# Decoder block of 64 items: key blocks written by ScalarE, second residual on GpSimd, fewer counting events, and a new order of the work

## The chip, the cores and the metric

One core of a Trainium2 chip runs the whole program. The metric is the device time of one execution in microseconds (us). The engines are TensorE (PE, matmuls), VectorE (DVE), ScalarE (ACT), GpSimd (POOL) and SyncE (SP, which issues DMAs).

## The reference, cut to what matters

There are 64 items of 128 tokens with 256 features. Each item passes three sublayers, each with a layer norm in front and a residual behind.

```python
x = x + attn(layernorm(x))               # 16 heads; 34 sampled keys give a measure per token and head;
                                         # only the top 34 tokens of a head attend, the rest get mean(v)
x = x + xattn(layernorm(x), ctx, ctx)    # q, k, v = relu(. @ W.T); softmax(q k / 4) v
x = x + ffn(layernorm(x))                # 8 experts of three layers, top 2 by a softmax gate
```

In `attn`, K = x W_k + b_k and Q likewise. The measure is `M = QKs.max(-1) - QKs.mean(-1)` over the sampled keys, and `top_k(M, 34)` chooses the tokens.

## The kernel before, in words

The kernel has two parts. The first handles the 64 items one after the other in a software pipeline. The second runs the experts over the tokens, which the first part has scattered by expert into a DRAM table (`dispatched`), tile by tile.

**The item pipeline.** A loop of 72 steps is written out at build time; `u` is the step. In step u, item u is loaded and normed and gets its queries and values; item u-1 gets its keys and its sampled scores (tA); item u-2 gets its attention scores and exp ("b" is the self-attention); item u-3 its output and the projections of the cross-attention (tC; "d" is the cross-attention); item u-4 the scores of "d"; item u-5 its exp, output and second residual (tG). Every second step works on a pair of items: an odd step runs the top-k search (`topk`: five rounds of max and match_replace on VectorE), an even one runs the gate (`gate`) and scatters the token rows with four indirect DMAs on GpSimd (`dispatch`). `par` is the parity of u.

**What sets the order.** Each engine has one queue of instructions, in the order in which its `step` function calls the pieces (the lists of `if on(...)` at the end of each `step`). Between engines there are only semaphores: `ge(engine, name, v)` waits until semaphore `name` has reached v, and `.then_inc` counts it up when an instruction has finished. `alone(engine)` puts an instruction that only counts up the semaphore `passed` between a wait and the operation behind it, so that the wait stands in front of the operation and not at it.

**Shared PSUM.** The four banks `sc` hold in turn: scores of "b" (VectorE takes the row maximum, `row_max`, L786), transposed scores of "d" (`scores_T`, L1149 and L1152; ScalarE takes exp, L530), scores of "d", transposed scores of "b", and the sampled scores (L1234; VectorE reduces them to the measure `mtok`, L921 and L924). Each writer waits until the reader in front of it is done. The maximum of a row goes from VectorE to GpSimd, which splits it into three bf16 parts (`max_parts`, L440 to L447), to TensorE, which turns it (`turn_max`, L1138), to ScalarE, and then as one more matmul into the transposed scores. `m0`, `m1` and `m2` are further banks, shared in the same way.

**Key blocks.** Two heads share a strip of 32 partitions, so the scores need the keys twice, each copy with the other head's rows set to zero (`kbd`, by the mask `hpair`). ScalarE copies the projected keys and their bias from PSUM into `kT` (L587; `xkT` for "d", L618), and GpSimd multiplies `kT` with the mask into `kbd` (`blocks`, L385) and into `ksbd` for the 35 sampled columns (`sampled_blocks`, L429).

**Residuals.** `after_b` (VectorE, L949) adds the self-attention's output to x; GpSimd has added the output bias before (`residual`, L401). `after_d` (VectorE) scales the cross-attention's output into `xatt` (L966) and adds it to x (L970). Each sum goes through bn_stats and bn_aggr (`moments` L803, `gather` L808), then through four small operations on GpSimd (`rstd`, L374 to L380), then through a ScalarE activation with scale and bias (L553).

Of the kernel before, what the change touches and what calls it, by code (L numbers as in the profile page):

```python
# [10 lines left out]
UM = U + 1  # L11
# [15 lines left out]
def decoder_block(nc, x, ctx, wq, bq, wk, bk, wv, bv, wo, bo, sidx, xwqT, xwkT, xwvT,  # L27
# [7 lines left out]
    with st:  # L35
# [49 lines left out]
        kT = sb("kT", [128, NC, L + UM])  # L85
        qT = {"b": sb("qT", [128, 2, NC, L]), "d": sb("xqT", [128, 2, NC, L])}

        kbd = {"b": sb("kbd", [128, 2, NC, 2, L]), "d": sb("xkbd", [128, 2, NC, 2, L])}
        vh = {"b": sb("vh", [128, 3, H, HS]), "d": sb("xvh", [128, 2, H, HS])}
        mean_v = sb("mean_v", [128, 2, D])  # L90
        ksbd = sb("ksbd", [128, NC, 2, UM])
# [21 lines left out]
        cT, xkT = sb("cT", [128, NC, L]), sb("xkT", [128, NC, L])  # L113
# [235 lines left out]
        def _(pool):  # L349
# [32 lines left out]
            def blocks(k, src, name, t, p):  # L382
                ge(pool, f"{name}_kT", t + 1)
                ge(pool, f"{k}_scoresT", t - 1)
                pool.tensor_tensor(kbd[k][:, p, :, :, :],  # L385
                                   src.unsqueeze(2).to_broadcast([128, NC, 2, L]),
                                   hpair[:, :].unsqueeze(1).unsqueeze(3).to_broadcast([128, NC, 2, L]),
                                   ALU.mult).then_inc(s(f"{k}_keys"), 1)

            pool.wait_ge(s("const_in"), 16 * CONST)  # L390

            def step(u, i, par):
                if is_int(u) and u == 3:
                    pool.wait_ge(s("late_in"), 16 * LATE)
                tA, tC, pC = u - 1, u - 3, parity(par, 3)
# [19 lines left out]
                def counts():  # L415
# [3 lines left out]
                    alone(pool)  # L419
# [6 lines left out]
                def sampled_blocks():  # L426
                    ge(pool, "a_kT", tA + 1)
                    ge(pool, "a_scored", tA)
                    pool.tensor_tensor(ksbd[:, :, :, :],  # L429
                                       kT[:, :, L:L + UM].unsqueeze(2).to_broadcast([128, NC, 2, UM]),  # L430
                                       hpair[:, :].unsqueeze(1).unsqueeze(3).to_broadcast([128, NC, 2, UM]),
                                       ALU.mult).then_inc(s("a_ksbd"), 1)

                def max_parts(k, t):
# [4 lines left out]
                    alone(pool)  # L439
# [4 lines left out]
                    alone(pool)  # L444
# [4 lines left out]
                def dispatch():  # L449
# [3 lines left out]
                    alone(pool)  # L453
# [4 lines left out]

                if on(u - 2):
                    max_parts("b", u - 2)  # L460
                if on(tC):
                    unselected()
                if on(u):
                    rstd(agl, rsl, "l", u)
                if on(tA):
                    sampled_blocks()
                if on(tC):
                    residual()
                if gate:
                    counts()  # L470
                if on(tA):
                    blocks("b", kT[:, :, 0:L], "a", tA, parity(par, 1))
                if on(u - 4):
                    max_parts("d", u - 4)
                if on(tC):
                    rstd(agc, rsc, "c", tC)
                if on(tC):
                    blocks("d", xkT[:, :, :], "e", tC, pC)
# [37 lines left out]
        def _(act):  # L516
# [8 lines left out]
            act.wait_ge(s("pool_const"), 1)  # L525

# [16 lines left out]
            def step(u, i, par):  # L543
# [138 lines left out]
                if on(tC):  # L682
                    ctx_T()
# [838 lines left out]
```

## Time and profile before

| quantity | value |
|---|---|
| time, median of 3 runs | 1801.52 us (1796.77 to 1802.16) |
| the profiled execution | 1799.71 us, its span 1797.9 us |
| busy over the span | PE 1626.4 us (90%), DVE 1117.1 (62%), ACT 901.9 (50%), POOL 909.0 (51%) |
| busy from 600 to 700 us | PE 91.87, DVE 72.85, ACT 54.61, POOL 53.57 |
| busy from 700 to 800 us | PE 94.49, DVE 71.73, ACT 56.27, POOL 52.85 |
| item part | to about 1300 us; it drains until about 1370 |
| expert tiles | about 1380 us to the end |
| granted clock of TensorE | 0.977 on average; 1.00 from 600 to 800 us |
| first residual's addition on GpSimd (L401, 128x256) | 725 ns, mean of 20 from 600 to 1000 us |

The span runs from the first to the last instruction of one profiled execution. Busy times are unions of an engine's instructions. A wait is idle time of an engine in front of an instruction, put down to what released it.

### The profile page before, as it was taken

Reading aid. Unit: us, or ns where it says so; the run is one execution under the profiler, and the core shown is the slowest. Engines: PE = TensorE matmul, PEld = TensorE weight load, DVE = VectorE, ACT = ScalarE, POOL = GpSimd, SP = SyncE. Lnnn points to the kernel's source line nnn. Section 1 sums busy time; section 2 is a strip of 40 time slices with the busy share of each in tenths; the row PEclk is TensorE's granted clock in tenths of the full one; section 3 lists DMA queues with packets and bytes.
Section 4 is the critical chain, followed back from the end, with each engine's and each line's share of the span. In section 5 each row is a group of like instructions: output and inputs, shape, how many; then the busy total and the mean of one; then the engine's idle time right before and its main releaser. Section 6 shows DMA issues by size and latency. Waiting matters only on the chain. (4 is left out here: it accounts for less than half of the span.)

```text
span 1797.9 us, 58903 instructions
## 1 busy us (share of the span) xinstructions
PE 1626.4 (90%) x20037; PEld 1374.3 (76%) x20038; DVE 1117.1 (62%) x3122; ACT 901.9 (50%) x1989; POOL 909.0 (51%) x1986
## 2 busy tenths in 40 slices
PE   4799999999999999999999999999863999999997
PEld 3677777777777777777777777777752888888886
DVE  1566777777777777777777777777643444444443
ACT  2355555555555555555555555555431444444443
POOL 2345555555555455555555455555432465555555
PEclk9999999999999999999999999999985999999999
DMA  2001111111111111011111111111034466555553
GB/s 80 17 20 32 38 35 32 32 38 38 41 32 32 38 35 31 32 38 47 32 33 36 34 34 32 36 38 40 23 122 171 79 98 95 89 91 91 95 90 54
DMA packets 73185, 94.30 MB, mean 52 GB/s; under 512 B 13168, under 2 KB 57456, under 8 KB 72944
## 3 DMA queue, kind: packets, MB, share of 16 engines
q0 software_dynamic: 26592, 34.18, 11.1%
q1 hardware_dynamic: 44704, 55.96, 10.7%
q8 instruction: 153, 2.51, 0.6%
q10 hardware_dynamic: 1648, 0.94, 0.2%
q14 instruction: 88, 0.72, 0.1%
HBM read 46.05 MB, written 46.81 MB: 52 GB/s over the span
## 5 line engine op out<-in xcount | busy, mean ns | idle before, releaser
L530 ACT ACTIVATE prT<-sc 128x1024 f32<-128x1024 f32 x128 | 124.1, 1021 | 121.3 <-PE sc L1152 121.3
L506 POOL DMA_INDIRECT out<-kbd,dest x72 | 112.4, 1561 | 111.3 <-DVE kbd L1109 70.7
L786 DVE TENSOR_REDUCE mx<-sc 128x16 f32<-128x2048 f32 x64 | 145.7, 2277 | 33.1 <-PE sc L1132 32.9
L456 POOL DMA_INDIRECT dispatched<-xrow,slot x128 | 127.5, 996 | 75.4 <-DVE slot L892 40.1
L786 DVE TENSOR_REDUCE xmx<-sc 128x16 f32<-128x2048 f32 x64 | 146.7, 2291 | 29.9 <-PE sc L1132 29.9
L530 ACT ACTIVATE xprT<-sc 128x1024 f32<-128x1024 f32 x128 | 124.1, 1021 | 67.0 <-PE sc L1152 61.9
L506 POOL DMA_INDIRECT out<-xkbd,dest x70 | 109.1, 1559 | 87.0 <-issue 51.4
L1470 PE MATMUL bank<-xall,xvh 128*128 x568 | 134.3, 379 | 1.0 <-issue 1.0
L1458 PE MATMUL sc<-vh,w 128*128 128x256 f32 x568 | 134.4, 379 | 0.2 <-DVE vh L1082 0.2
L1470 PEld LDWEIGHTS bank<-xall,xvh 128*128 128x128 f32 x568 | 107.8, 190 | 16.0 <-issue 1.4
L1458 PEld LDWEIGHTS sc<-vh,w 128*128 128x128 f32 x568 | 102.5, 190 | 11.5 <-issue 0.4
L1149 PE MATMUL sc<-xqT,xkbd 32*128 32x128 f32 x2048 | 98.6, 307 | 13.0 <-DVE mx L786 12.9
L1149 PEld LDWEIGHTS sc<-xqT,xkbd 32*128 32x128 f32 x2048 | 87.4, 190 | 26.9 <-issue 26.5
L1149 PEld LDWEIGHTS sc<-qT,kbd 32*128 32x128 f32 x2048 | 80.9, 185 | 21.1 <-issue 21.1
L735 ACT ACTIVATE w<-xall 128x1024 f32 x71 | 75.0, 1057 | 42.2 <-issue 29.6
L1149 PE MATMUL sc<-qT,kbd 32*128 32x128 f32 x2048 | 96.1, 303 | 0.0
L1093 DVE TENSOR_SCALAR xvh<-sc,xall 128x256 f32<-128x256 f32 x71 | 34.4, 484 | 94.1 <-PE sc L1458 94.1
L949 DVE TENSOR_TENSOR xall<-bank,xall 128x256 f32<-128x256 f32 x64 | 27.2, 424 | 98.3 <-PE bank L1303 98.3
L1223 PE MATMUL bank<-xnT,wkv_s 128*128 128x163 f32 x512 | 86.2, 311 | 1.2 <-ACT qT L579 1.2
L1439 PE MATMUL sc<-prT,w 128*128 128x256 f32 x284 | 85.5, 383 | 0.6 <-ACT xprT L720 0.6
L1439 PE MATMUL sc<-xprT,w 128*128 128x256 f32 x284 | 85.4, 383 | 0.0
L440 POOL CAST mxp<-mx 128x16 bf16<-128x16 f32 x64 | 12.9, 201 | 134.8 <-DVE mx L786 125.7
(225 smaller groups left out, 4449.6 us busy)
## 6 DMA issues: line engine op xcount, KB each, us to landing
prT<-dispatched SPq DMA_DIRECT2D x36, 265.0 KB, 2.7
xprT<-dispatched SPq DMA_DIRECT2D x35, 265.0 KB, 2.7
xall<-in_x SPq DMA_DIRECT2D x64, 128.0 KB, 2.2
cin<-in_ctx SPq DMA_DIRECT2D x64, 128.0 KB, 2.1
out<-xall SPq DMA_DIRECT2D x64, 128.0 KB, 1.7
xall<-in_experts SPq DMA_DIRECT2D x8, 770.0 KB, 12.8
dispatched<-padrow SPq DMA_DIRECT2D x9, 265.0 KB, 3.1
dispatched<-xrow,slot POOLq DMA_INDIRECT x128
```

What stands on the lines that cost most here:

```text
L456: pool.indirect_dma_start(rows_d, bass.IndirectOffsetOnAxis(ap=slot[:, j % 2, b, k:k + 1], axis=0), xrow[:, j % 2, b, :], None).then_inc(s ...
L506: pool.indirect_dma_start(out.rearrange("b p n -> (b p) n"), bass.IndirectOffsetOnAxis(ap=dest[:, q, sub:sub + 1], axis=0), y[q][:, sub, : ...
L530: act.activation(prT[k][:, 8 * half:8 * half + 8, :], sc[:, 1024 * half:1024 * half + 1024].rearrange("p (h l) -> p h l", h=H // 2), ACT.E ...
L735: act.activation(w12[:, q % 2, :], wt[:, bass.ds(e, 1), 0:2 * WL].rearrange("p a n -> p (a n)"), ACT.Copy) .then_inc(s("w_chosen"), 1)
L786: dve.reduce_max(mx[k][:, :, :], sc[:, :].rearrange("p (r j l) -> p r j l", r=4, j=4), AX, negate=True)\
L949: dve.tensor_tensor(tile(tC), m1[:, 0:D], tile(tC), ALU.add).then_inc(s("c_x1"), 1)
L1093: dve.tensor_scalar(h2[:, 1, :], bank[3][:, 0:TR], wt[:, bass.ds(e, 1), 3 * WL + NC + 1], 0.0, ALU.add, ALU.max)\
L1149: mm(sc[:, 512 * r + L * j:512 * r + L * j + L], kbd[k][strip(r), p, j // 2, j % 2, :], qT[k][strip(r), p, j // 2, :], start=True, stop=False)
L1223: last = mm(m0[:, c * (L + UM):(c + 1) * (L + UM)], wkv_s[:, k, c * 128:(c + 1) * 128], xnT[:, k, :], start=(k == 0), stop=(k == NC - 1))
L1439: last = mm(bank[c][:, 0:TR], weights(q, 0, k, c), x3T[k], start=(k == 0), stop=(k == NC - 1))
L1458: last = mm(bank[2 + c][:, 0:TR], weights(q, 1, k, c), h1[:, k, :], start=(k == 0), stop=(k == NC - 1))
L1470: last = mm(bank[4 + hf][:, t * D:(t + 1) * D], h2[:, k, rows], last_weights(e, k), start=(k == 0), stop=(k == NC - 1))
```

## The change

- **Key blocks on ScalarE.** `kT`, `xkT` and `ksbd` are gone, and so are GpSimd's `blocks` and `sampled_blocks`. ScalarE reads the projected keys in PSUM once for each masked copy, with the mask as scale (`hpair[:, e]`), and for "b" the masked bias as bias (`bk_e`): four activations for "b" in place of two, two for "d" in place of one. The sampled columns become the last 35 of each block of `kbd["b"]`, which grows to 163 columns.
- **Second residual on GpSimd** (`second_residual`), between `xatt` and the moments. VectorE keeps the scaling.
- **Events taken out.** `alone` is gone from GpSimd's `counts`, `max_parts` and `dispatch`, and from VectorE's top-k rounds, `moments`, `gather` and `gate_choice`. It stays on SyncE, on TensorE and in the expert part.
- **A new order** of the pieces on all four engines. On TensorE: the projection of keys ahead of `max_b`; `out_b` and `turn_rows` behind `scores_T("b")` and `turn_od`; the sampled scores ahead of values and queries; `turn_xn2` last.

No transfer is added, removed or moved on SyncE; `dispatch` stays last in its step on GpSimd.

```diff
-        kT = sb("kT", [128, NC, L + UM])
...
-        kbd = {"b": sb("kbd", [128, 2, NC, 2, L]), "d": sb("xkbd", [128, 2, NC, 2, L])}
+        kbd = {"b": sb("kbd", [128, 2, NC, 2, L + UM]), "d": sb("xkbd", [128, 2, NC, 2, L])}
...
-        ksbd = sb("ksbd", [128, NC, 2, UM])
+        bk_e = sb("bk_e", [128, NC, 2])
...
-        cT, xkT = sb("cT", [128, NC, L]), sb("xkT", [128, NC, L])
+        cT = sb("cT", [128, NC, L])
...
-            def blocks(k, src, name, t, p):
-                ge(pool, f"{name}_kT", t + 1)
-                ge(pool, f"{k}_scoresT", t - 1)
-                pool.tensor_tensor(kbd[k][:, p, :, :, :],
-                                   src.unsqueeze(2).to_broadcast([128, NC, 2, L]),
-                                   hpair[:, :].unsqueeze(1).unsqueeze(3).to_broadcast([128, NC, 2, L]),
-                                   ALU.mult).then_inc(s(f"{k}_keys"), 1)
...
-                    alone(pool)
                     pool.tensor_copy(before[:, 0, :], chosen[:, :]).then_inc(s("f_before0"), 1)
...
-                def sampled_blocks():
-                    ge(pool, "a_kT", tA + 1)
-                    ge(pool, "a_scored", tA)
-                    pool.tensor_tensor(ksbd[:, :, :, :],
-                                       kT[:, :, L:L + UM].unsqueeze(2).to_broadcast([128, NC, 2, UM]),
-                                       hpair[:, :].unsqueeze(1).unsqueeze(3).to_broadcast([128, NC, 2, UM]),
-                                       ALU.mult).then_inc(s("a_ksbd"), 1)
+                def second_residual():
+                    ge(pool, "g_scaled", tG + 1)
+                    pool.tensor_tensor(xall[:, tG, :], xatt[:, :], xall[:, tG, :], ALU.add).then_inc(s("g_x2"), 1)
...
-                    alone(pool)
                     pool.tensor_copy(part[0], mx[k][:, :, :]).then_inc(s(f"{k}_parts"), 1)
...
-                    alone(pool)
                     pool.tensor_copy(part[1], mxr[k][:, :, :]).then_inc(s(f"{k}_parts"), 1)
...
-                    alone(pool)
                     for b in range(2):
...
+                if on(u):
+                    rstd(agl, rsl, "l", u)
                 if on(u - 2):
                     max_parts("b", u - 2)
-                if on(tC):
-                    unselected()
-                if on(u):
-                    rstd(agl, rsl, "l", u)
-                if on(tA):
-                    sampled_blocks()
-                if on(tC):
-                    residual()
                 if gate:
                     counts()
-                if on(tA):
-                    blocks("b", kT[:, :, 0:L], "a", tA, parity(par, 1))
+                if on(tC):
+                    unselected()
                 if on(u - 4):
                     max_parts("d", u - 4)
                 if on(tC):
+                    residual()
+                if on(tG):
+                    second_residual()
+                if on(tC):
                     rstd(agc, rsc, "c", tC)
-                if on(tC):
-                    blocks("d", xkT[:, :, :], "e", tC, pC)
                 if on(u - 5):
                     rstd(agf, rsf, "f", u - 5)
                 if gate:
...
+            act.wait_ge(s("samp_ready"), 1)
...
                 def keys_b():
                     ge(act, "a_projK", tA + 1)
-                    ge(act, "b_keys", tA)
+                    ge(act, "b_scoresT", tA - 1)
                     for c in range(NC):
-                        last = act.activation(kT[:, c, :], m0[:, c * (L + UM):(c + 1) * (L + UM)], ACT.Identity,
-                                              bias=bk_s[:, c:c + 1])
-                    last.then_inc(s("a_kT"), 1)
+                        for e in range(2):
+                            act.activation(kbd["b"][:, pA, c, e, :], m0[:, c * (L + UM):(c + 1) * (L + UM)], ACT.Identity,
+                                           bias=bk_e[:, c, e:e + 1], scale=hpair[:, e:e + 1]).then_inc(s("b_keys"), 1)
...
                 def keys_values_d():
                     ge(act, "e_projected", tC + 1)
-                    ge(act, "d_keys", tC)
-                    act.activation(xkT[:, :, :], two(m2), ACT.Relu).then_inc(s("e_kT"), 1)
+                    ge(act, "d_scoresT", tC - 1)
+                    for e in range(2):
+                        act.activation(kbd["d"][:, pC, :, e, :], two(m2), ACT.Relu, scale=hpair[:, e:e + 1])\
+                            .then_inc(s("d_keys"), 1)
                     ge(act, "d_pv", tC - 1)
                     act.activation(vh["d"][:, pC, :, 0:DH], m2[:, 256:512].rearrange("p (h d) -> p h d", h=H),
                                    ACT.Relu).then_inc(s("d_values"), 1)
...
+                if gate:
+                    gate_exp()
                 if on(u - 6):
                     gate_rows_T()
-                if gate:
-                    gate_exp()
                 if on(tG):
                     exp("d", tG, 0)
                 if on(tG):
...
+                if on(tG):
+                    copy_o("d", tG, "g")
                 if on(tA):
                     mean()
-                if on(tG):
-                    copy_o("d", tG, "g")
                 if on(tC):
                     keys_values_d()
-                if on(u):
-                    xn_T()
                 if on(u - 2):
                     exp("b", u - 2, 0)
                 if on(u - 2):
                     exp("b", u - 2, 1)
+                if on(u):
+                    xn_T()
                 if on(tC):
                     xn2_rows()
                 if topk:
                     measure_T()
+                if gated:
+                    logits()
+                if on(tC):
+                    xn2_T()
+                if on(u - 4):
+                    max_d_T()
                 if on(u):
                     queries_b()
-                if gated:
-                    logits()
                 if on(tG):
                     gate_rows()
-                if on(u - 4):
-                    max_d_T()
-                if on(tC):
-                    xn2_T()
...
+            for e in range(2):
+                dve.tensor_scalar(bk_e[:, :, e], bk_s[:, :], hpair[:, e:e + 1], None, ALU.mult)
...
             def top_max(j, r):
                 ge(dve, "k_mT", j + 1)
                 ge(dve, "k_taken", j * 5 + r, ANY)
-                alone(dve)
                 dve.max(top8[:, :], mT[r % 2][:, :]).then_inc(s("k_max"), 1)
 
             def top_taken(j, r):
                 ge(dve, "k_max", j * 5 + r + 1, ANY)
-                alone(dve)
                 dve.match_replace(mT[(r + 1) % 2][:, :], top8[:, :], mT[r % 2][:, :], GONE).then_inc(s("k_taken"), 1)
 
             def moments(src, stt, name):
-                alone(dve)
                 dve.bn_stats(stt[:, :], src).then_inc(s(f"{name}_stats"), 1)
 
             def gather(stt, ag, name, t):
                 ge(dve, f"{name}_stats", t + 1)
-                alone(dve)
                 dve.bn_aggr(ag[:, :], stt[:, :]).then_inc(s(f"{name}_aggr"), 1)
...
+                    ge(dve, "g_x2", tG)
                     dve.tensor_tensor(heads(xatt[:, :]), O[:, :, 0:DH],
                                       xrden[:, :].unsqueeze(2).to_broadcast([128, H, DH]), ALU.mult)\
                         .then_inc(s("g_scaled"), 1)
-                    ge(dve, "g_scaled", tG + 1)
-                    dve.tensor_tensor(tile(tG), xatt[:, :], tile(tG), ALU.add).then_inc(s("g_x2"), 1)
...
+                if on(u):
+                    x_moments()
                 if topk:
                     top_max(j, 0)
                 if topk:
@@ -987,46 +966,44 @@
                     top_taken(j, 1)
                 if topk:
                     top_max(j, 2)
+                if gate:
+                    gate_shift()
                 if topk:
                     top_taken(j, 2)
                 if topk:
                     top_max(j, 3)
+                if gate:
+                    gate_probs()
                 if topk:
                     top_taken(j, 3)
                 if topk:
                     top_max(j, 4)
-                if gate:
-                    gate_shift()
                 if topk:
                     selected()
                 if gate:
-                    gate_probs()
-                if on(u):
-                    x_moments()
+                    gate_choice()
                 if topk:
                     selection()
                 if gate:
-                    gate_choice()
+                    gate_marks()
                 if on(tC):
                     context_b()
                 if on(u - 4):
                     row_max("d", u - 4)
-                if gate:
-                    gate_marks()
+                if on(tG):
+                    after_d()
                 if on(tC):
                     after_b()
+                if on(tG):
+                    out_moments()
                 if gate:
                     gate_places()
-                if on(tG):
-                    after_d()
-                if on(tG):
-                    out_moments()
                 if on(tA):
                     sampled()
+                if gate:
+                    gate_slots()
                 if on(u):
                     values_b()
-                if gate:
-                    gate_slots()
...
             def scores(k, t, p):
                 ge(pe, f"{k}_queries", t + 1)
-                ge(pe, f"{k}_keys", t + 1)
+                if k == "b":
+                    ge(pe, "b_keys", 4 * t + 4, 4 * B)
+                else:
+                    ge(pe, "d_keys", 2 * t + 2, 2 * B)
                 ge(pe, f"{k}_probs", 2 * t, 2 * B)
...
-                                  kbd[k][strip(r), p, c, :, :].rearrange("p e l -> p (e l)"), start=True, stop=True)
+                                  kbd[k][strip(r), p, c, :, 0:L], start=True, stop=True)
...
                 def turn_rows():
                     ge(pe, "l_xn", u + 1)
-                    ge(pe, "a_kT", u)
+                    ge(pe, "b_keys", 4 * u, 4 * B)
...
                 def sampled_scores():
-                    ge(pe, "a_ksbd", tA + 1)
...
-                                      ksbd[strip(r), c, :, :].rearrange("p e u -> p (e u)"), start=True, stop=True)
+                                      kbd["b"][strip(r), pA, c, :, L:L + UM], start=True, stop=True)
...
                 def ready_m2():
-                    ge(pe, "e_kT", tC + 1)
+                    ge(pe, "d_keys", 2 * tC + 2, 2 * B)
...
+                if on(tA):
+                    project_keys()
                 if on(u - 2):
                     max_b()
-                if on(tA):
-                    project_keys()
...
-                if on(u):
-                    turn_rows()
-                if on(tC):
-                    out_b()
                 if on(u - 2):
                     scores_T("b", u - 2, par)
                 if on(tG):
                     turn_od()
+                if on(tC):
+                    out_b()
+                if on(u):
+                    turn_rows()
                 if gate:
                     places()
+                if on(tA):
+                    sampled_scores()
                 if on(u):
                     values_queries()
-                if on(tA):
-                    sampled_scores()
-                if on(tC):
-                    turn_xn2()
                 if measured:
                     turn_measure()
                 if gated:
                     logits()
                 if on(u - 4):
                     max_d()
+                if on(tC):
+                    turn_xn2()
```

## Rows read from the trace of the kernel before

**Rows 1.** Waits of TensorE, 600 to 1000 us: total, times, longest.
```profile
PE bank L1348 <- DVE mtok L924: 8.0, 10, 1.1
```

**Rows 2.** Timeline of TensorE: start, duration, line, what, [idle before].
```profile
806.54 1.15 PE L1132 MATMUL sc<-kbd,qT 32*128 32x256 f32 x16
...
810.59 0.50 PE L1149 MATMUL sc<-xqT,xkbd 32*128 32x128 f32 x8 [0.42 <-DVE mx L786]
...
814.08 0.22 PE L1138 MATMUL bank<-ident_h,mxp 128*128 128x128 bf16 x1 [1.35 <-POOL mxp L447]
...
821.64 0.50 PE L1149 MATMUL sc<-qT,kbd 32*128 32x128 f32 x8
...
823.62 1.03 PE L1212 MATMUL bank<-wkv_s,xnT 128*128 128x256 f32 x4
...
826.08 0.44 PE L1177 MATMUL bank<-eye,xn 128*128 128x128 f32 x2
...
827.51 1.15 PE L1132 MATMUL sc<-kbd,qT 32*128 32x256 f32 x16
...
831.15 0.50 PE L1149 MATMUL sc<-xqT,xkbd 32*128 32x128 f32 x8
...
833.19 1.33 PE L1223 MATMUL bank<-xnT,wkv_s 128*128 128x163 f32 x8
...
835.46 1.15 PE L1132 MATMUL sc<-xkbd,xqT 32*128 32x256 f32 x16
...
839.00 0.72 PE L1205 MATMUL bank<-eye,xn 128*128 128x163 f32 x4
...
840.51 0.50 PE L1149 MATMUL sc<-qT,kbd 32*128 32x128 f32 x8
...
846.73 1.15 PE L1132 MATMUL sc<-kbd,qT 32*128 32x256 f32 x16
```

**Rows 3.** VectorE: timeline, then a group (busy, mean ns), 600 to 1000 us.
```profile
800.43 0.42 DVE L949 TENSOR_TENSOR xall<-bank,xall 128x256 f32<-128x256 f32 x1 [1.29 <-PE bank L1303]
801.01 0.43 DVE L803 BATCH_NORM_STATS2 stc<-xall 128x6 f32<-128x256 f32 x1 [0.16 <-DVE xall L949]
...
805.15 0.69 DVE L921 TENSOR_REDUCE smax<-sc 128x16 f32<-128x544 f32 x1
805.87 0.17 DVE L924 TENSOR_TENSOR mtok<-smax,sc 128x16 f32<-128x16 f32 x1
...
808.18 2.26 DVE L786 TENSOR_REDUCE mx<-sc 128x16 f32<-128x2048 f32 x1
...
828.72 2.29 DVE L786 TENSOR_REDUCE mx<-sc 128x16 f32<-128x2048 f32 x1 [1.02 <-PE sc L1132]
...
L970 DVE TENSOR_TENSOR xall<-xatt,xall 128x256 f32<-128x256 f32 x20 | 19.6, 979 | 0.7
...
1329.12 0.42 DVE L970 TENSOR_TENSOR xall<-xatt,xall 128x256 f32<-128x256 f32 x1
```

**Rows 4.** ScalarE: timeline, and two groups of 600 to 1000 us.
```profile
823.25 1.94 ACT L530 ACTIVATE prT<-sc 128x1024 f32<-128x1024 f32 x2 [1.92 <-PE sc L1152]
...
L587 ACT ACTIVATE kT<-bank,bk_s 128x163 f32<-128x163 f32 x40 | 13.3, 381 | 0.0
L553 ACT ACTIVATE xn<-xall,rsl 128x256 f32<-128x256 f32 x20 | 12.0, 600 | 20.4 <-POOL rsl L380 20.4
```

**Rows 5.** Timeline of GpSimd, steady part and drain.
```profile
807.88 1.07 POOL L456 DMA_INDIRECT dispatched<-xrow,slot  x1 [1.37 <-DVE slot L892]
...
812.76 0.21 POOL L440 CAST mxp<-mx 128x16 bf16<-128x16 f32 x1
...
1330.61 0.21 POOL L374 TENSOR_TENSOR rsf<-agf,epsc 128x1 f32<-128x1 f32 x1
...
1332.48 1.07 POOL L456 DMA_INDIRECT dispatched<-xrow,slot  x1 [0.68 <-issue]
```

More of the change, by code:

```diff
@@ L394, in step @@
                     pool.wait_ge(s("late_in"), 16 * LATE)
-                tA, tC, pC = u - 1, u - 3, parity(par, 3)
+                tC, pC, tG = u - 3, parity(par, 3), u - 5
                 j = i - 4
@@ L457, in dispatch @@
                                                     xrow[:, j % 2, b, :], None).then_inc(s("dispatched"), 16)
+                if on(u):
+                    rstd(agl, rsl, "l", u)
                 if on(u - 2):
                     max_parts("b", u - 2)
+                if gate:
+                    counts()
                 if on(tC):
                     unselected()
-                if on(u):
-                    rstd(agl, rsl, "l", u)
-                if on(tA):
-                    sampled_blocks()
-                if on(tC):
-                    residual()
-                if gate:
-                    counts()
-                if on(tA):
-                    blocks("b", kT[:, :, 0:L], "a", tA, parity(par, 1))
                 if on(u - 4):
@@ L851, in gate_choice @@
                     ge(dve, "f_top", jF + 1)
-                    alone(dve)
                     for b in range(2):
@@ L903, in selected @@
                     ge(dve, "k_top2", j + 1)
-                    alone(dve)
                     dve.match_replace(mT[1][:, :], top2[:, :], mT[0][:, :], GONE).then_inc(s("k_taken"), 1)
@@ L1013, in step @@
                     row_max("d", u - 4)
-                if gate:
-                    gate_marks()
+                if on(tG):
+                    after_d()
                 if on(tC):
                     after_b()
+                if on(tG):
+                    out_moments()
                 if gate:
                     gate_places()
-                if on(tG):
-                    after_d()
-                if on(tG):
-                    out_moments()
                 if on(tA):
                     sampled()
+                if gate:
+                    gate_slots()
                 if on(u):
                     values_b()
-                if gate:
-                    gate_slots()
             run_bodies(dve, step)
@@ L1148, in scores_T @@
                     for r in range(4):
-                        mm(sc[:, 512 * r + L * j:512 * r + L * j + L], kbd[k][strip(r), p, j // 2, j % 2, :],
+                        mm(sc[:, 512 * r + L * j:512 * r + L * j + L], kbd[k][strip(r), p, j // 2, j % 2, 0:L],
                            qT[k][strip(r), p, j // 2, :], start=True, stop=False)
@@ L1227, in sampled_scores @@
                 def sampled_scores():
-                    ge(pe, "a_ksbd", tA + 1)
+                    ge(pe, "b_keys", 4 * u, 4 * B)
                     ge(pe, "b_queries", tA + 1)
@@ L1239, in ahead_m2 @@
                     ge(pe, "d_mxT", u - 4)
-                    ge(pe, "e_kT", tC)
+                    ge(pe, "d_keys", 2 * tC, 2 * B)
                     ge(pe, "d_values", tC)
@@ L1331, in ready_m2 @@
                 def ready_m2():
-                    ge(pe, "e_kT", tC + 1)
+                    ge(pe, "d_keys", 2 * tC + 2, 2 * B)
                     ge(pe, "d_values", tC + 1)
```

## The prediction

> **What bounds the kernel now.** I read the page first, then the table of busy time by stretch, the waits of TensorE, and last the four engines' timelines over one pair of steps. The page's slices show two parts: 64 items up to about 1300 us, then, after a drain, the expert tiles. The change touches only the first part; the tiles' key buffer keeps its contiguous slice, and their waits stay. In the item part TensorE is busy over 90% of the time and every other engine under 75%, so only what TensorE waits for counts. Its waits between 600 and 1000 us are three, each once in two steps: the measure of the items, which comes late by 0.80 [rows 1], the turn of the maxima of "b" (814.08), and the transposed scores of "d" behind the row maximum (810.59) [rows 2]. The timeline repeats every two steps: `scores("b")` starts at 806.54, 827.51 and 846.73 [rows 2], so an odd step (the top-k one) takes 20.97 us, an even one (the gate) 19.22, a pair 40.19. Of that 1.35 + 0.80 + 0.42 = 2.57 us are waits. The rest is TensorE's own work, which the change keeps matmul for matmul. So at best 2.57 us a pair can go, about 80 us over some 31 full pairs; the question is which waits remain under the new order.
>
> **New order on TensorE.** With S the start of `scores("b")` and T that of `scores_T("b")`, the spacing of the starts [rows 2] gives the lengths: S to `scores_T("d")` 3.64; that, the turn of o and `max_b` 2.04; the projection of keys 1.3; from `scores("d")` to the turn of rows 3.54; turn of rows and `out_b` together 1.51; `scores_T("b")` and `turn_od` 1.98; values, queries and sampled scores together 2.46.
>
> *Row maximum of "d".* It needs 1.21 from the start of the matmuls to its own start and 2.29 for itself [rows 3], and 0.15 to reach TensorE (810.44 to 810.59, [rows 2, 3]): 3.65. It was covered by 3.54 + 1.51; the 1.51 now comes behind `scores_T("b")`, so 0.11 of wait is new in each step: 0.22 a pair.
>
> *Exp of "b".* ScalarE starts it 1.61 after T and needs 1.94 [rows 4]; with some 0.1 to be seen, 3.65. The sampled scores, which reuse the same banks, come now at 1.98 + 1.51 = 3.49: 0.16 of wait a step, 0.32 a pair.
>
> *Measure.* The sampled scores now stand ahead of values and queries, and TensorE wants the measure at about T + 3.65 + 2.46 = T + 6.1. VectorE starts x1 at T + 3.05 (end of `out_b`). From there to the end of the measure the old timeline took 5.6 us (800.43 to 806.04, [rows 3]), but in that stood 1.85 of other things: reciprocal and scaling of "d", now ahead of x1 (0.75), the residual (0.92, and its gap), and a wait for places. What is left is 2.7 to 2.9, plus 0.15: ready at about T + 5.9 to 6.1. The 0.80 goes, with little slack.
>
> *Events taken away.* Behind a counting event an operation starts 0.16 after the one it depends on (x1 to its moments), without one 0.03 (smax to mtok) [rows 3]. In front of an odd step's row maximum of "b" stand two or three of these; with x_moments now ahead of the top-k rounds (0.7 us of work that used to follow them), the 0.35 saved lets the maximum start at S + 1.2 instead of S + 1.64. The 0.42 then goes nearly to zero. If the events gave nothing, the maximum would start near S + 1.8 and the wait be 0.6: those are the bounds.
>
> **Work moved between engines.** *ScalarE* writes key blocks itself. A key activation with one pointer operand takes 381 ns; one with two, on a wider tile read from SBUF, 600 [rows 4]. So each new one costs between 0.38 and 0.60: four for two in "b" adds 0.76 to 1.64 us, two for one in "d" 0.38 to 0.82; I take 1.4 in all, since the key tile is narrower and in PSUM. The Trainium skill (ScalarE: Activation LUTs, What ACT_TABLE_LOAD costs) puts each pointer operand at about 93 ns, by which the addition would be an estimated 1.3. It is hidden: ScalarE is about 55% busy, it has finished keys of "b" by S + 11 at the latest and is wanted next for the context at S + 11; the "d" blocks and values end 1.2 after the projection, and exp of "b" cannot start before 1.61 after T. Without that cover it would cost its 1.4 a step. In return sampled scores and `scores` no longer wait for a GpSimd pass over the keys.
>
> *GpSimd* loses 2.5 us of block passes and gains the second residual, by the first one's 725 ns (the table above). On VectorE that addition took 979 ns in the steady part, but 0.42 where GpSimd was idle (1329.12) [rows 3]: both its inputs lie in SBUF, and it stood behind the key pass of GpSimd. So scaled o to x2 takes as long as before with hand-overs (some 1.0), but VectorE is free meanwhile for x1. Other two-SBUF-input operations of VectorE can be held for 0.7 instead of 1.0; I put this at nothing.
>
> *What stays late.* In an odd step GpSimd comes out of four scatter DMAs and only then looks at the maxima of "b". It now does `rstd` first. Even step: c's moments are ready at T + 4.2 (x1's start, 0.42, 0.43 and 0.18 with short gaps); S, the next step's start, is T + 6.1 and 0.75 for the measure, the maxima of "d" and xn2, T + 6.85. From the start of a `rstd` to the first scatter 1332.48 - 1330.61 = 1.87 passed, 0.68 of it in front of the scatter [rows 5]: a `rstd` is 1.19. Two of them bring GpSimd to T + 6.55, the slots being ready by then, and 0.68 later the first scatter starts; the four take 812.76 - 807.88 = 4.88 [rows 5]: S + 5.3. `rstd` of the new item: S + 6.5; the parts of the maxima took 1.32 until TensorE [rows 2, 5], less 0.11 for an event: S + 7.7. TensorE is there at 3.65 + 2.04 + 1.3 = S + 7.0. So 0.7 of the old 1.35 stays, although the projection was moved ahead. Bounds: nothing, if the scatters start where the slots are ready early, and 1.35.
>
> **Sum.** New waits a pair: 0.22 + 0.32 + 0.7, and 0.1 for places behind x1: 1.34 against 2.57, so 1.23 less. Times 31 pairs: 38 us. Filling and draining, where the same chains stand open, give 3 more. The profiled execution took 1799.7 us (its span 1797.9 and 1.8 around it), 0.1% under the median of the runs; 1799.7 - 41 = 1759, which I also take for the median.
>
> **Rivals.**
> - *The removed events save nothing.* Then the odd step's maximum waits 0.6, the measure 0.1, and the parts, TensorE arriving later, 0.4; with 0.22, 0.32 and 0.1 that is 1.75, 0.8 less a pair: 1773. For it: the operations behind an event are short, and the gap may move elsewhere. Against: 0.16 and 0.03 in the same chain. The Trainium skill (VectorE: DVE Perf Modes, The DRAIN you can't avoid) says that semaphores between chained operations cost nothing extra; by it this rival would hold, but the row with 0.16 speaks against taking it for events counted apart.
> - *All waits go but the two thin covers.* The scatters start on the slots, and the projection covers the rest: 2.0 less a pair, 62 us and 5 at the ends: 1733.
> - *The row maximum of "d" starts late*, and the change is slower. Before, 5.05 us lay over it, so VectorE could be 1.4 late for nothing; now every microsecond is TensorE's. In front of it stands the context of "b", behind the unselected mean, which GpSimd makes after the maxima and the counts. In an even step I have the context done at S + 8.3, the maximum wanted at S + 9.2; in an odd one 10.0 and 10.2. From 0.6 more a step the gain is gone; at 1.0 a step the pair is 0.8 longer, 25 us: 1825. The odd step's margin of 0.2 speaks for it; that the selection is turned no later than before against it.
> - *Nothing changes:* new hand-overs between VectorE and GpSimd eat what was won; about 1800.
>
> **How the numbers follow.** My forecast 0.55 (its own range 1743 to 1772), events without effect 0.15, all waits gone 0.15, no change 0.05, slower 0.10. A difference of 0.3% (5 us) is about what the measurement can tell. Faster 0.85, same 0.05, slower 0.10. Range 1728 to 1786: the low end is the 1733 case with a little more at the ends, the high end the second with 0.4 lost a pair.
>
> **What would show it.** Right: a pair of 38.9 to 39.0 us; no wait for the measure; `scores_T("d")` waiting under 0.1; 0.1 before `scores_T("b")` and 0.16 before the sampled scores in each step; in odd steps about 0.7 at the turned maxima, behind the scatters; dependent VectorE operations 0.04 apart; key activations of 0.45 to 0.5. TensorE over 96% busy. Wrong: a new wait before `scores_T("b")` of over 0.5, exp of "b" starting later than 1.6 after T, or the measure still waited for.

## The result, and the profile after

The changed kernel takes 1747.05 us (median of 4 runs, 1746.02 to 1748.11) against 1801.22 before. The ratio is 0.9704, 95% interval 0.9687 to 0.9721: 54 us less, where 42 were forecast, and inside the range of 1728 to 1786. The profiled execution has a span of 1744.2 us. Its page:

```profile
span 1744.2 us, 58197 instructions
PE 1623.0 (93%) x20037; PEld 1368.6 (78%) x20038; DVE 1038.2 (60%) x3060; ACT 1007.3 (58%) x2181; POOL 802.8 (46%) x1858
```

VectorE and GpSimd are down by 79 and 106 us against the table of before, ScalarE is up by 105. TensorE's busy time has hardly moved, its share has.

Waits of TensorE between 600 and 1000 us: total, times, longest.

```profile
PE bank L1118 <- POOL mxp L431: 4.1, 9, 0.6
PE sc L1129 <- DVE mx L770: 3.7, 10, 0.7
PE sc L1214 <- ACT prT L510: 2.2, 10, 0.2
```

The measure [rows 1] is no longer waited for. The turned maxima still are (4.1 us in ten pairs, 13.5 before), and so are the transposed scores of "d" (3.7 against 4.1). The exp of "b" is new.

Timeline of TensorE over the stretch that [rows 2] show of before:

```profile
798.64 1.15 PE L1112 MATMUL sc<-xkbd,xqT 32*128 32x256 f32 x16
...
802.29 0.50 PE L1129 MATMUL sc<-qT,kbd 32*128 32x128 f32 x8
...
806.14 0.68 PE L1214 MATMUL sc<-kbd,qT 32*128 32x70 f32 x16
806.75 1.13 PE L1192 MATMUL bank<-wkv_s,xnT 128*128 128x256 f32 x4
...
808.61 0.27 PE L1328 MATMUL bank<-eye,mtok 128*32 128x128 f32 x1
808.71 0.22 PE L1118 MATMUL bank<-ident_h,xmxp 128*128 128x128 bf16 x1
808.77 0.39 PE L1157 MATMUL bank<-eye,xn 128*128 128x128 f32 x2
809.09 1.15 PE L1112 MATMUL sc<-kbd,qT 32*128 32x256 f32 x16
...
813.06 0.50 PE L1129 MATMUL sc<-xqT,xkbd 32*128 32x128 f32 x8 [0.33 <-DVE mx L770]
...
815.04 1.28 PE L1203 MATMUL bank<-xnT,wkv_s 128*128 128x163 f32 x8
816.88 0.22 PE L1118 MATMUL bank<-ident_h,mxp 128*128 128x128 bf16 x1 [0.56 <-POOL mxp L431]
...
825.71 0.68 PE L1214 MATMUL sc<-kbd,qT 32*128 32x70 f32 x16 [0.22 <-ACT prT L510]
...
828.18 0.96 PE L1321 MATMUL bank<-gw_s,x3p 128*128 128x8 f32 x8
...
829.36 1.15 PE L1112 MATMUL sc<-kbd,qT 32*128 32x256 f32 x16
...
840.91 0.50 PE L1129 MATMUL sc<-qT,kbd 32*128 32x128 f32 x8
```

`scores("b")` starts at 809.09 and 829.36: an odd step of 20.27 us. From `scores_T("b")` at 802.29 to the same place at 840.91 a pair took 38.62; over the ten pairs it is mostly 38.50, against 40.2 before. The 1.7 us less, over 32 pairs, is the 54. The whole gain lies in the item part: from the first `scores("b")` to the last it took 1257.5 us before (31.6 to 1289.1) and 1202.7 after (30.15 to 1232.9).

VectorE, ScalarE and GpSimd in that stretch, and ScalarE's two new groups (mean ns behind the busy time), beside [rows 3 to 5]:

```profile
799.85 2.29 DVE L770 TENSOR_REDUCE xmx<-sc 128x16 f32<-128x2048 f32 x1 [0.97 <-PE sc L1112]
...
805.34 0.42 DVE L927 TENSOR_TENSOR xall<-bank,xall 128x256 f32<-128x256 f32 x1
805.79 0.43 DVE L784 BATCH_NORM_STATS2 stc<-xall 128x6 f32<-128x256 f32 x1
...
808.80 0.42 DVE L876 TENSOR_TENSOR vh<-bank,bv_s 128x256 f32<-128x256 f32 x1 [0.25 <-PE bank L1195]
...
810.65 2.26 DVE L770 TENSOR_REDUCE mx<-sc 128x16 f32<-128x2048 f32 x1
...
819.49 2.29 DVE L770 TENSOR_REDUCE xmx<-sc 128x16 f32<-128x2048 f32 x1 [0.24 <-PE sc L1112]
```

```profile
803.89 1.94 ACT L510 ACTIVATE prT<-sc 128x1024 f32<-128x1024 f32 x2 [0.39 <-PE sc L1132]
...
L568 ACT ACTIVATE kbd<-bank,bk_e,hpair 128x163 f32<-128x163 f32 x84 | 34.1, 497 | 0.0
L599 ACT ACTIVATE xkbd<-bank,hpair 128x256 f32<-128x256 f32 x42 | 17.6, 471 | 11.0 <-PE bank L1276 11.0
```

```profile
805.26 0.73 POOL L418 TENSOR_TENSOR xall<-xatt,xall 128x256 f32<-128x256 f32 x1 [1.31 <-DVE xatt L945]
...
808.84 0.19 POOL L379 TENSOR_TENSOR rsf<-rsf 128x1 f32<-128x1 f32 x1
809.62 1.07 POOL L439 DMA_INDIRECT dispatched<-xrow,slot  x1 [0.59 <-issue]
...
813.55 0.96 POOL L439 DMA_INDIRECT dispatched<-xrow,slot  x1 [0.31 <-issue]
814.53 0.20 POOL L373 TENSOR_TENSOR rsl<-agl,epsc 128x1 f32<-128x1 f32 x1
...
815.66 0.20 POOL L425 CAST mxp<-mx 128x16 bf16<-128x16 f32 x1
```

x1 ends at 805.76 and its moments start at 805.79, 0.03 later, where it was 0.16. VectorE waits 0.25 in front of the copy of the values at 808.80 and only then starts the new item's moments and the top-k rounds, so the row maximum of "b" begins at 810.65, which is S + 1.56 (S is the start of `scores("b")`, T that of `scores_T("b")`, as in the prediction). What it waits for are not the values themselves: their matmuls (L1192) started at 806.75 and end by 807.9. `values_queries` counts its semaphore up once, behind the queries (L1195), which end at 808.8. Signalling the values by themselves was not tried. GpSimd finishes the four scatters at 814.5, does `rstd` until 815.7 and only then looks at maxima that have been ready since 812.91.

### The profile page after: what moved, and what is told of

It reads as the page before. It is cut to its first block, busy times and chain, and to the rows that moved or that the text cites. A ratio compares the mean times of both kernels' runs of the same rounds, so it can differ in the third digit from the quotient of the medians.

```text
span 1744.2 us, 58197 instructions
## 1 busy us (share of the span) xinstructions
PE 1623.0 (93%) x20037; PEld 1368.6 (78%) x20038; DVE 1038.2 (60%) x3060; ACT 1007.3 (58%) x2181; POOL 802.8 (46%) x1858
## 4 chain that ended last, share of the span: by engine, by line
PE 74%; POOL 13%; issue 6%; DVE 4%; ACT 1%; DMA 1%; SPq 0%; POOLq 0%; ACTq 0%; DVEq 0%
PE sc L1129 7%; PE sc L1419 7%; PE sc L1438 7%; PE bank L1450 7%; POOL dispatched L439 6%; PE bank L1157 6%; PE sc L1112 6%; PE bank L1151 6%; PE bank L1164 5%; PE bank L1276 3%; PE bank L1283 3%; PE bank L1192 2%; PE bank L1203 2%; PE bank L1195 2%; PE bank L1409 2%
## 5 line engine op out<-in xcount | busy, mean ns | idle before, releaser
L425 POOL CAST xmxp<-xmx 128x16 bf16<-128x16 f32 x64 | 12.7, 198 | 246.2 <-DVE xmx L770 246.2
L942 DVE RECIPROCAL xrden<-bank 128x16 f32<-128x16 f32 x64 | 16.5, 257 | 149.9 <-PE bank L1157 149.9
L568 ACT ACTIVATE kbd<-bank,bk_e,hpair 128x163 f32<-128x163 f32 x256 | 103.8, 497 | 0.0
L1129 PEld LDWEIGHTS sc<-qT,kbd 32*128 32x128 f32 x2048 | 85.4, 187 | 21.6 <-issue 21.2
L533 ACT ACTIVATE xn<-xall,rsc 128x256 f32<-128x256 f32 x64 | 38.4, 600 | 102.0 <-POOL rsc L379 102.0
L418 POOL TENSOR_TENSOR xall<-xatt,xall 128x256 f32<-128x256 f32 x64 | 46.6, 728 | 87.3 <-DVE xatt L945 87.3
```

The costliest lines, as they stand in the source:

```text
L568: act.activation(kbd["b"][:, pA, c, e, :], m0[:, c * (L + UM):(c + 1) * (L + UM)], ACT.Identity, bias=bk_e[:, c, e:e + 1], scale=hpair[:, ...
L1129: mm(sc[:, 512 * r + L * j:512 * r + L * j + L], kbd[k][strip(r), p, j // 2, j % 2, 0:L], qT[k][strip(r), p, j // 2, :], start=True, stop= ...
```

## The experiments

Twelve kernels ran, four at a time, each set beside the kernel before on its own chip. The ratios are to that kernel, with 95% intervals. The medians of the kernel before were 1798.2, 1799.3 and 1800.3 us in the three sets and 1801.2 beside the changed kernel, so a difference in us taken between two sets is uncertain by up to 3 us.

### One part alone on the kernel before

**Key blocks on ScalarE.**

```diff
-    blocks("b", kT[:, :, 0:L], "a", tA, parity(par, 1))    # GpSimd; likewise sampled_blocks and "d"
+    for e in range(2):                                      # ScalarE, in keys_b; likewise for "d"
+        act.activation(kbd["b"][:, pA, c, e, :], m0[...], ACT.Identity, bias=bk_e[:, c, e:e + 1], scale=hpair[:, e:e + 1])
```

> The kernel before with the key blocks written by ScalarE as its only change (old order, events kept, residual on VectorE). My theory: GpSimd's key pass was what held VectorE's second residual, so that addition falls from 979 ns to about 0.42 us, the measure comes 0.5 earlier and its wait shrinks from 0.8 to 0.25 a pair; the other two waits stay. About 17 us less: 1784. Rival: ScalarE's 1.4 us more a step is not hidden in the old order; then no gain, 1800 or more.

1807.4 us, ratio 1.0047 (1.0023 to 1.0070): slower. Its waits of TensorE, VectorE's residual as a group, and a piece of the timelines of VectorE and GpSimd in an even step:

```profile
PE bank L1123 <- POOL mxp L430: 13.3, 10, 1.4
PE bank L1333 <- DVE mtok L906: 6.9, 10, 0.7
PE sc L1134 <- DVE mx L768: 4.4, 10, 0.8
PE bank L1162 <- DVE ctxv L926: 3.5, 10, 0.7
```

```profile
L952 DVE TENSOR_TENSOR xall<-xatt,xall 128x256 f32<-128x256 f32 x20 | 8.5, 425 | 0.7
...
806.38 0.59 DVE L918 TENSOR_TENSOR wsel<-rden,sel 128x16 f32<-128x16 f32 x1
```

```profile
806.21 0.73 POOL L392 TENSOR_TENSOR xall<-xall,bo_s 128x256 f32<-128x256 f32 x1
```

The first half of the theory held: the residual takes 425 ns instead of 979 [rows 3], as GpSimd's key pass is gone. The gain did not follow. The measure is still waited for by 0.69 a pair, because its floor is TensorE's own order: between the sampled scores and the turned measure stands only the turn of xn2, and VectorE needs longer than that for the measure. The other 0.35 a pair is new, in front of the turned context. GpSimd's first residual, which used to stand behind the pass for the sampled keys, now runs while VectorE wants `wsel`, an operation with two inputs in SBUF, and holds it for 0.59 us instead of 0.17. The rival's mechanism was not seen in the even step, where ScalarE was idle ahead of the context; that it costs something in the odd step is not excluded.

**Second residual on GpSimd.**

```diff
-    dve.tensor_tensor(tile(tG), xatt[:, :], tile(tG), ALU.add).then_inc(s("g_x2"), 1)
+    pool.tensor_tensor(xall[:, tG, :], xatt[:, :], xall[:, tG, :], ALU.add).then_inc(s("g_x2"), 1)
```

> The kernel before with the second residual on GpSimd (behind rstd of c, ahead of the key pass of d) as its only change. My theory: the chain from the scaled output to its moments stays about as long, since GpSimd is in its rstd until then; 0.3 a pair at most, 1790 to 1800. Rival: freeing VectorE of 1 us a step is itself the gain; then 20 us or more.

1794.7 us, ratio 0.9978 (0.9968 to 0.9987): as expected. The measure's wait is 6.9 us in ten pairs, the same floor.

**Events taken out.**

```diff
     ge(dve, f"{name}_stats", t + 1)
-    alone(dve)
     dve.bn_aggr(ag[:, :], stt[:, :]).then_inc(s(f"{name}_aggr"), 1)    # and likewise at the other places
```

> The kernel before with the counting events taken out of GpSimd and VectorE as its only change. My theory: each dependent operation starts 0.11 earlier; the wait of scores_T of d (0.42) goes, the measure comes 0.25 earlier, but TensorE then waits longer for the maxima of b, which are bound by the scatters: about 0.45 a pair less, 1786. Rival (events cost nothing): 1800.

1782.7 us, ratio 0.9916 (0.9896 to 0.9936). All waits of TensorE in the 400 us:

```profile
PE bank L1128 <- POOL mxp L444: 14.7, 10, 1.5
PE bank L1338 <- DVE mtok L914: 6.9, 10, 0.7
```

The wait of `scores_T("d")` is gone, the measure is at its floor, and the turned maxima are waited for a little longer (14.7 against 13.5). Events cost time.

**The new order.** The four lists are those of the changed kernel, with the key passes put into GpSimd's.

> The kernel before with the new order as its only change: key passes on GpSimd (sampled block and block of b behind the unselected mean, block of d behind rstd of c), residual on VectorE, events kept. My theory: the order needs the other parts. GpSimd comes to the scatters 1 us later because of the key pass of d, VectorE is later by the residual and the events; waits of 2.6 to 3.1 a pair, 1800 to 1815. Rival: the order carries the gain by itself, about 1755.

1794.5 us, ratio 0.9979 (0.9969 to 0.9989). The order by itself gives almost nothing:

```profile
PE sc L1149 <- DVE mx L786: 12.4, 10, 1.6
PE bank L1138 <- POOL mxp L447: 8.8, 10, 0.9
PE bank L1321 <- DVE xall L949: 2.8, 10, 0.3
PE sc L1234 <- ACT prT L530: 2.3, 10, 0.3
```

Together 2.6 a pair, as expected, but the kernel is 5 us under the range I gave. The measure's wait is gone, and in its place `scores_T("d")` waits 1.24 a pair. The parts alone come to +9, -4, -15 and -4 us, a sum of -14; together they give -54.

### One part taken back from the changed kernel

**The old order** on all four engines, everything else as changed.

> The changed kernel with the old order on all four engines (key blocks on ScalarE, residual on GpSimd behind rstd of c, no events). My theory: the measure's wait and that of scores_T of d go, that for the turned maxima of b stays at 1.35 or more, since the projection of keys no longer stands ahead of it; waits of about 1.6 a pair, 1769. Rival (the order is all): 1795 or more, as key blocks alone cost time in the old order.

1787.4 us, ratio 0.9939 (0.9922 to 0.9956). The other three parts are worth 12 us in the old order, not 31:

```profile
PE bank L1118 <- POOL mxp L431: 14.4, 10, 1.5
PE bank L1328 <- DVE mtok L902: 7.5, 11, 0.7
```

The measure is at its floor of 0.7 again, although VectorE is now idle in front of it, until the sampled scores come:

```profile
600.59 0.72 DVE L899 TENSOR_REDUCE smax<-sc 128x16 f32<-128x544 f32 x1 [0.21 <-PE sc L1214]
```

No earlier VectorE can remove that wait. I had not seen that floor.

**Events back.**

> The changed kernel with all counting events put back. My theory: the tight chains of the new order (x1 to the measure; top-k rounds ahead of the row maximum of b) are 0.35 longer each, 0.6 a pair, 1767. Rival (events cost nothing): 1747.

1765.4 us, ratio 0.9813 (0.9796 to 0.9829), 18 us above the changed kernel. `scores_T("d")` waits 7.7 us in ten pairs instead of 3.7. The rival is out.

**Residual back on VectorE.**

> The changed kernel with the second residual on VectorE again, straight behind the scaling. My theory: x1 comes 0.3 later, and with it places and the normed x2 in even steps; the measure has slack: 0.2 to 0.4 a pair, 1753 to 1760. Rival (it only freed an idle engine): 1747.

1754.3 us, ratio 0.9748 (0.9732 to 0.9765), 7 us above. TensorE waits 2.8 us in ten pairs for x1 in front of places, as worked out.

**Key passes back on GpSimd.**

> The changed kernel with the key passes back on GpSimd (sampled block and block of b behind the unselected mean, block of d behind rstd of c); new order, residual on GpSimd and no events stay. My theory: the pass of d delays rstd of f and so the scatters by 1.04 us in even steps, and the turned maxima of odd steps with them; some 1.0 a pair, 1775 to 1785. Rival: the key passes are off the path, as the run with key blocks alone on the kernel before suggests (slower by 0.5%): 1747 or less.

1772.4 us, ratio 0.9848 (0.9826 to 0.9870), 25 us above:

```profile
PE bank L1133 <- POOL mxp L448: 10.2, 10, 1.3
PE sc L1144 <- DVE mx L788: 7.6, 10, 1.0
```

The turned maxima cost 1.02 a pair instead of 0.41 and the row maximum 0.76 instead of 0.37. The same part costs 9 us in the old order and is worth 25 in the new.

**Projection of keys behind the turned maxima again.**

```diff
-                if on(tA):
-                    project_keys()
                 if on(u - 2):
                     max_b()
+                if on(tA):
+                    project_keys()
```

> The changed kernel with the projection of keys behind the turned maxima of b again, as its only change. My theory: in odd steps TensorE reaches max_b 1.1 to 1.25 us earlier for nothing and waits that much more; 35 us more, 1782. Rival: the place of the projection is indifferent: 1747.

1788.7 us, ratio 0.9944 (0.9927 to 0.9960), 42 above in the median. The wait for the turned maxima is 16.7 us in eleven odd steps and the pair takes 39.65, 1.15 more, which makes 37 us over 32 pairs. The profiled execution is the fastest of the four (1781.2, 35 above that of the changed kernel), and the longer pairs cover that whole difference. The other three took 1788 to 1792; two of these had a mean granted clock of 0.970 and 0.971 instead of 0.978, and what makes up their rest was not looked into. This one swap carries most of the order's gain.

### What still binds

**Maxima ahead of rstd** on GpSimd.

```diff
-                if on(u):
-                    rstd(agl, rsl, "l", u)
                 if on(u - 2):
                     max_parts("b", u - 2)
+                if on(u):
+                    rstd(agl, rsl, "l", u)
```

> The changed kernel with GpSimd splitting the maxima of b ahead of rstd of the new item. My theory: behind the scatters the parts are ready 1.1 us earlier, the wait for the turned maxima (0.5 a pair) goes, and rstd has 1 us of slack before ScalarE wants it: 15 us less, 1732. Rival: something behind it is as late as the maxima (the selection, or the context before the row maximum of d), so that the wait only moves: 1747.

1732.1 us, ratio 0.9623 (0.9606 to 0.9641): 15 under the changed kernel. The wait for the turned maxima is gone.

**Row maximum of "b" ahead of x_moments** in odd steps.

```diff
-                if on(u):
+                if on(u) and not topk:
                     x_moments()
...
                     row_max("b", u - 2)
+                if on(u) and topk:
+                    x_moments()
```

> The changed kernel with x_moments straight behind the row maximum of b in odd steps (it stood ahead of the top-k rounds). My theory: the row maximum starts at S + 1.2 and the wait of scores_T of d (0.37 a pair) goes, but the turned maxima are bound by the scatters and rstd on GpSimd, so TensorE waits there by as much more: 1745 to 1747, no change. Rival (the two waits are independent): 12 us less, 1735.

1747.0 us, ratio 0.9703 (0.9687 to 0.9720): no change, and the trace shows why:

```profile
PE bank L1120 <- POOL mxp L431: 7.5, 10, 1.0
...
PE sc L1131 <- DVE mx L770: 0.2, 1, 0.2
```

The 3.7 us of `scores_T("d")` have moved to the turned maxima, 7.5 instead of 4.1. Two waits in one step were one delay, set by GpSimd.

**Both**, with x_moments behind the last top-k round.

> The changed kernel with both: GpSimd splits the maxima of b ahead of rstd of the new item, and x_moments stands behind the last top-k round in odd steps. My theory: with the scatters no longer binding, the 0.4 of scores_T of d now counts in full: 12 us under the kernel with the first alone (1732), so 1720. Rival: the selection or the normed rows come late instead and it stays at 1732.

1730.4 us, ratio 0.9615 (0.9599 to 0.9631), the fastest kernel here, but 1.7 us under the first alone and not 12; their intervals overlap. The rival holds. Waits of TensorE, then the context of "b" on VectorE and what it waits for on GpSimd:

```profile
PE bank L1159 <- DVE ctxv L922: 2.5, 9, 0.5
PE sc L1216 <- ACT prT L510: 2.4, 10, 0.3
```

```profile
810.82 0.43 DVE L922 TENSOR_TENSOR ctxv<-ctxa,umean 128x256 f32<-128x256 f32 x1 [0.67 <-POOL umean L401]
```

```profile
808.97 0.19 POOL L373 TENSOR_TENSOR rsl<-agl,epsc 128x1 f32<-128x1 f32 x1 [0.55 <-DVE agl L788]
...
810.11 0.62 POOL L401 TENSOR_TENSOR umean<-mean_v,nsel 128x256 f32<-128x256 f32 x1
```

`rstd`, now behind the maxima and started late because its moments come late, stands in front of the unselected mean; VectorE waits 0.67 for it, and TensorE for the context that it is to turn (L1159). The row maximum of "d" behind the context is not late: it starts at 811.18, 1.22 behind its scores (809.96), as in the changed kernel. Putting the mean ahead of `rstd` in odd steps was not tried.

## Why the prediction was right, and where its terms were off

- *TensorE bounds the item part, so only its waits count:* right. GpSimd's load fell by 106 us and ScalarE's rose by 105; the key blocks by themselves cost time all the same.
- *The measure's 0.80 goes:* right (808.61, no wait). The reason lies in TensorE's order, not in VectorE being earlier: 0.69 stays in every kernel with the old order that was looked at.
- *Row maximum of "d", 3.65 against a cover of 3.54:* the 3.65 is right, 802.29 - 798.64 and 821.92 - 818.27. The cover was too small. It was measured up to the turn of rows, 0.86 behind the start of the values of "d" (819.27 to 820.13 before); in front of `scores_T`, whose matmuls use 32 rows, a projection of the same shape takes 0.95 to its successor (`out_b`, 820.69 to 821.64 before). So the cover is 3.63, and 0.02 a step is new and not 0.11. In the fastest kernel, where the maximum is ready by 813.6, `scores_T("b")` still starts 0.96 behind the projection (812.90 to 813.86).
- *Exp of "b" seen at T + 3.65:* too early. The sampled scores start at T + 3.85 in the even step and 825.71 - 821.92 = 3.79 in the odd one. Exp begins at 1.60 and lasts 1.94, as said; from its end to TensorE it takes 0.25 and not 0.1 (825.46 to 825.71).
- *Row maximum of "b" at S + 1.2, so no wait:* wrong, S + 1.56 and 0.33 of wait. The step failed at VectorE: the copy of the values (808.80) waits 0.25 for the semaphore behind the queries, which end only 0.33 in front of S, so the new item's moments start at S + 0.06.
- *Turned maxima 0.7:* 0.41 to 0.46 on average, 0.56 in the step shown. The chain was right: scatters to S + 5.4 (5.3 said), `rstd` of 1.13. TensorE came later than said, by the 0.33 of the point before. The two terms together are 0.8 against 0.7.
- *Events 0.11 each:* right in size where an addition or a max stands in front (0.12 to 0.13); in front of the max of a top-k round an event costs only 0.02. "Events save nothing" was put 14 us above the forecast; the kernel with the events back is 18 above the changed one. The Trainium skill (VectorE: DVE Perf Modes, The DRAIN you can't avoid) has semaphores between chained operations cost nothing; the measurement decides for the separate counting events of this kernel, and they cost 15 us on the kernel before and 18 on the changed one.
- *Second residual:* 0.73 us on GpSimd (805.26), worth 7 us in the new order. *Other held operations of VectorE,* put at nothing: right for the changed kernel, `wsel` took 0.53 in the odd step before (816.16) and takes 0.54 now (817.79). It was wrong for the key blocks alone, where `wsel` is held in the even step too and 0.35 a pair is lost. *ScalarE's new work:* 497 ns for a key activation of "b" and 471 for one of "d", within the bounds of 0.38 and 0.60. A step's six new activations occupy 1.62 + 0.84 us (34.1 and 17.6 us over 21 steps), the three old ones 0.67 + 0.38: 1.4 more, as said, because activations in a row overlap; summed one by one it would be 1.8. The Trainium skill (ScalarE: Activation LUTs, What ACT_TABLE_LOAD costs) gives 93 ns for the second pointer operand; on the 381 of before that is an estimated 474 for "b", 23 under what was measured. The 1.3 that the prediction drew from the 93 ns does not come out of it: on the 381 and 384 ns of before, four for two and two for one are an estimated 1.13 + 0.57 = 1.7, summed one by one.
- *TensorE's own work stays 37.6 a pair, and waits go from 2.57 to 1.34:* the part of the sum that was mis-sized most, since two measures were mixed. The old waits (1.35, 0.80, 0.42) are idle times of the profile; the new ones are differences between distances of starts. By idle time alone the own work did stay: from 600 to 1000 us TensorE was busy for 372.6 us before and 388.6 after, which is about 37.5 a pair in both. Its idle time fell from 27.4 to 11.4 us, 2.8 to 1.1 a pair, and that is the whole 1.7; 97% busy fits the forecast of over 96. By distances of starts the waits left add up to more than said (0.22, about 0.66 for exp and places, 0.8), and yet the pair is 38.5, not 38.96. The pieces at the end of a step are shorter in the new order. Measure, maxima of "d" and xn2 take 0.48 us in the even step (808.61 to 809.09), where I had 0.75; in the odd step logits, maxima and xn2 take 829.36 - 828.18 = 1.18, where the same pieces took 827.51 - 826.08 = 1.43 [rows 2]. That is 0.5 a pair. About another 0.3 lies in the old waits: they are 1.35 and 0.80 as idle time, but between starts they were some 0.15 longer each (812.08 to 814.08 for the turn of o, which takes 0.50 without a wait, 832.64 to 833.14; 845.09 to 846.29 for the turn of xn, which takes 0.28). The smaller differences of the other pieces were not summed up.
- *The slower rival* (row maximum of "d" late) did not come: VectorE was idle for 0.97 (799.85) and 0.24 (819.49) in front of it. The 0.24 is the small margin that was said. It does not limit the fastest kernel, where TensorE waits for the context and not for this maximum.

## What to carry to other kernels

Read a wait of the bounding engine together with the piece that stands in front of it in its own queue: if the order sets a floor, as for the measure here, no faster helper removes the wait. Parts of a change need not add up: here the new order gains 4 us by itself and the key blocks lose 9, but taken back from the whole they cost 40 and 25, because each alone only uncovers the next wait. And when two waits in one step trace back to one late engine, as those for the row maximum and the turned maxima of "b" here, removing the first only lengthens the second.

## What the runs showed of the hardware

- An operation of VectorE with two inputs in SBUF is held by a long tensor operation of GpSimd: 979 ns beside the key pass and 425 ns without it for the same addition; 0.59 instead of 0.17 for `wsel` beside the residual (it ends at 806.97, the residual at 806.94). An addition with one input in PSUM was not held: 0.42 (805.34) beside GpSimd's 0.73 (805.26). A late GpSimd operation can so delay VectorE without any semaphore between them.
- A counting event between a wait and its operation costs VectorE up to 0.13 us: 0.16 against 0.03 behind an addition, 0.15 against 0.03 from a max to its match_replace, but 0.02 in front of the next max. A top-k round takes 0.90 us with its two events and 0.76 without (629.43 to 630.33 with events back, 814.04 to 814.80 in the changed kernel).
- The same short matmuls take different time with different neighbours: `max_d` to its successor 0.06 us in front of a turn (808.71 to 808.77), 0.23 in front of the scores (846.50 to 846.73 before). A projection of four 128x256 matmuls takes 0.86 to its successor in front of a turn and 0.95 in front of score matmuls on 32 rows.
